# Helical attention: the order of the work within a turn, on four engines

### What does this kernel compute?

```
q = x @ Wq.T + bq;  k = x @ Wk.T + bk;  v = x @ Wv.T + bv      # 16 heads of 8 features
q_hel = einsum('bshd,hed->bshe', qh, Whel) + bhel              # 64 features a head: 32 pairs
k_hel = einsum('bshd,hed->bshe', kh, Whel) + bhel
qn = q_hel's pairs / their length;  kn = k_hel's pairs / their length    # then scrambled
helical = einsum('bhpsc,bhptc->bhst', qn, kn) / 32
dot = einsum('bshd,bthd->bhst', qh, kh) / sqrt(8)
attn = softmax(0.5 * dot + 0.5 * helical)
out = einsum('bhst,bthd->bshd', attn, vh) @ Wo.T + bo
```

### What was edited?

Helical products come first in TensorE's turn and components first in VectorE's. The four groups of turnings of TensorE, sixteen transposes, then stand in one stretch. GpSimd squares the components of turn m in turn m, not a turn later. The clamp of turn m stands at the end of VectorE's turn m, instead of at the head of turn m + 1. Two waits go with it: `attend` waits for the components of a turn one later, and `helical` for the copy of an output one turn older. ScalarE's and SyncE's lists stay as they are.

```diff
 # GpSimd
                     def body(m, k):
-                        q, w = m - 1, m - 4
+                        w = m - 4
                         reached(pool, out_mm, m - 5)
-                        if live(q, TURNS):
-                            squares(q, (k - 1) % 2, 0)
-                            squares(q, (k - 1) % 2, 1)
+                        if live(m, TURNS):
+                            squares(m, k % 2, 0)
+                            squares(m, k % 2, 1)
 # TensorE, attend
-                        pe.wait_ge(comp_ok, min(2 * o + 9, 2 * TURNS) if isinstance(o, int) else 2 * o + 9)
+                        pe.wait_ge(comp_ok, min(2 * o + 11, 2 * TURNS) if isinstance(o, int) else 2 * o + 11)
 # TensorE, helical
-                        reached(pe, out_ok, m - 4)
+                        reached(pe, out_ok, m - 5)
 # TensorE
                         a, o, w = m - 3, m - 4, m - 5
+                        if live(m, TURNS):
+                            helical(m, k)
                         if live(a, TURNS):
                             score(a, (k - 3) % KINDS)
                         if live(w, TURNS):
...
                             turn(o, 0)
                             turn(o, 1)
-                        if live(m, TURNS):
-                            helical(m, k)
-                        if live(o, TURNS):
                             turn(o, 2)
                             turn(o, 3)
 # VectorE
                         r, a, o = m - 1, m - 3, m - 4
-                        if live(r, TURNS):
-                            clamp(r, (k - 1) % 2)
+                        if live(m, TURNS):
+                            components(m, k, 0)
+                            components(m, k, 1)
                         if live(a, TURNS):
                             maximum(a, 0)
                             maximum(a, 1)
...
                             maximum(a, 2)
                             maximum(a, 3)
-                        if live(m, TURNS):
-                            components(m, k, 0)
-                            components(m, k, 1)
                         if live(r, TURNS):
                             units(r, (k - 1) % 2, 0)
                             units(r, (k - 1) % 2, 1)
+                        if live(m, TURNS):
+                            clamp(m, k % 2)
```

### Where does the old version spend its time?

How to read it: one execution, slowest core, us unless ns; L and a number is a source line. 1 busy time by engine, 2 the same in 40 slices (tenths; PEclk the granted TensorE clock), 3 DMA queues, 4 the chain that set the end, 5 groups by cost and what they waited for, 6 DMA issues and landing times. The chain is left out here.

```text
span 4161.6 us, 86593 instructions
## 1 busy us (share of the span) xinstructions
PE 3148.1 (76%) x22928; PEld 2488.1 (60%) x22928; DVE 2622.7 (63%) x8135; ACT 1835.0 (44%) x5245; POOL 1629.5 (39%) x2887
## 2 busy tenths in 40 slices
PE   6999999999994548999996457888885765333177
PEld 5888888888883536777775343555554553222155
DVE  5666666666663365666664252777774456999954
ACT  4555555555552224555552123666664333111023
POOL 2222222222223734444442741444542231666633
PEclk9999999999995779999996777999998787666588
DMA  8200000000001320000001320001111120000003
GB/s 138 31 1 4 4 0 4 4 0 4 4 0 54 90 61 11 3 3 4 3 7 46 91 68 11 27 27 34 35 30 42 32 72 2 1 1 1 1 20 91
DMA packets 159509, 110.79 MB, mean 27 GB/s; under 512 B 24625, under 2 KB 148801, under 8 KB 159105
## 3 DMA queue, kind: packets, MB, share of 16 engines
q1 hardware_dynamic: 145408, 81.46, 8.7%
q0 software_dynamic: 13184, 27.19, 1.9%
q10 hardware_dynamic: 768, 0.53, 0.1%
HBM read 45.86 MB, written 43.87 MB: 22 GB/s over the span
## 5 line engine op out<-in xcount | busy, mean ns | idle before, releaser
L351 POOL TENSOR_TENSOR aa_prob<-aa_prob,aa_inv 128x128 f32<-128x128 f32 (+1 forms) x512 | 248.6, 506 | 918.5 <-DVE aa_inv L567 918.5
L663 POOL TENSOR_TENSOR ab_prob<-ab_prob,ab_inv 128x128 f32<-128x128 f32 (+1 forms) x512 | 248.2, 506 | 334.4 <-DVE ab_inv L819 327.5
L374 PE MATMUL aa_proj<-aa_xs,aa_w 128*128 128x256 f32 x1280 | 362.5, 398 | 13.0 <-DMA aa_w<-in_L_attn_a_W_qkv 11.7
L787 ACT ACTIVATE ab_prob<-ab_ps_score,ab_low 128x128 f32<-128x128 f32 (+1 forms) x512 | 211.5, 424 | 303.6 <-PE ab_ps_turn L721 301.6
L482 ACT ACTIVATE aa_qkv<-aa_proj 128x512 f32<-128x512 f32 x384 | 229.3, 597 | 258.6 <-PE aa_proj L374 197.9
L2262 PE MATMUL dr_bank<-da_rT,da_spread 128*128 (+1 forms) x256 | 96.8, 467 | 242.2 <-ACT dr_RW L2280 234.4
L1792 POOL TENSOR_TENSOR lm_sq<-lm_comp 128x512 f32<-128x512 f32 x128 | 161.2, 1259 | 271.9 <-DVE lm_comp L1958 259.4
L2312 POOL TENSOR_TENSOR dr_toward<-dr_S,XN 128x64 f32<-128x64 f32 x512 | 179.8, 370 | 216.7 <-DVE dr_S L2341 151.6
L374 PEld LDWEIGHTS aa_proj<-aa_xs,aa_w 128*128 128x128 f32 x1280 | 214.1, 191 | 45.2 <-issue 13.2
L540 DVE SCALAR_TENSOR_TENSOR aa_look<-aa_th_look,aa_ahead 128x384 f32<-128x384 f32 x256 | 183.1, 715 | 88.7 <-ACT aa_th_look L488 88.7
L813 DVE TENSOR_REDUCE ab_low<-ab_ps_score 128x1 f32<-128x128 f32 (+1 forms) x512 | 147.5, 351 | 141.2 <-PE ab_ps_score L714 141.2
(11 more groups left out here) (510 smaller groups left out, 9721.0 us busy)
## 6 DMA issues: line engine op xcount, KB each, us to landing
rt_pairs<-rt_empty SPq DMA_DIRECT2D x2, 4615.0 KB, 44.8
lm_feat<-la_qk SPq DMA_DIRECT2D x64, 128.0 KB
rt_slots<-rt_empty SPq DMA_DIRECT2D x2, 2515.5 KB, 44.5
fa_xin<-rt_back SPq DMA_DIRECT2D x8, 512.0 KB, 7.2
fb_xin<-rt_back SPq DMA_DIRECT2D x8, 512.0 KB, 7.3
lm_staged<-la_stack SPq DMA_DIRECT2D x32, 128.0 KB, 2.2
lm_feat<-la_qk SPq DMA_DIRECT2D x256, 8.0 KB
XN<-rt_back SPq DMA_DIRECT2D x8, 512.0 KB, 5.9
```

Source lines behind the costliest of these rows:

```text
L351: ins = nc.gpsimd.tensor_tensor(prob[:, h, a:b], prob[:, h, a:b], inv[:, h, t:t + 1].broadcast_to([P, b - a]), ALU.mult)
L374: ins = nc.tensor.matmul(proj[:, i * SEQ:(i + 1) * SEQ], w[:, m, :], xs[:, k, :], start=True, stop=True)
L663: ins = nc.gpsimd.tensor_tensor(prob[:, h, a:b], prob[:, h, a:b], inv[:, h, t:t + 1].broadcast_to([P, b - a]), ALU.mult)
L787: nc.scalar.activation(prob[:, h, a:b], ps_score[:, h, a:b], ACT.Exp, bias=low[:, h, t:t + 1], accum_out=total[:, h, t:t + 1]).then_inc(ex ...
```

### How fast was the old version?

| | |
|---|---|
| median of 3 executions | 4161.46 us (4160.51 to 4163.69) |
| the profiled execution, own time | 4163.31 us |
| its span, first to last instruction | 4161.6 us |
| mean granted TensorE clock | 0.878 of full speed |
| TensorE busy over the whole span | 76% |
| VectorE, ScalarE, GpSimd busy | 63%, 44%, 39% |
| the phase "lm" | from about 2585 to 3180 us |

### What did the forecast say?

A ring of engines waiting on each other, not TensorE, was taken to set the 8.91 us turn. Gain 71.2 less SyncE's loss 36.3 gave 34.9 us: 4128.4 from the profiled 4163.3, 4126.6 for the median, range 4096 to 4151.

### Did it help?

The kernel now needs 0.85% less time.

The changed kernel takes 4125.43 us (median of 4 executions, 4124.67 to 4126.41), the kernel before 4162.34 in the same comparison. The ratio is 0.9915, with a 95% interval of 0.9903 to 0.9928. The forecast was 4126.6 in a range of 4096 to 4151. The span fell from 4161.6 to 4123.0 us, by 38.6, and all of it in the loop.

The account below looks back on a forecast made before the run.

Parts of the forecast that it names:

- The ring: Helical attention: clamp, inverse root, copy-out, helical products, components and squares wait in a circle, 8.91 us a turn; the change cuts it.
- The new turn: TensorE's turn after the change: helical, score and values' products plus four turnings, 7.78 us, between 7.33 and 8.4.
- the score term: Score products' part of TensorE's new turn, start to start: 1.06 + 1.06 + 1.08 us.
- The gain without SyncE: Helical loop: 63 turns shortened from 8.91 to 7.78 us, 71.2 us gained before SyncE's loss.
- the filling of the loop: Start of the loop, a few turns shorter in waits; counted at nothing.
- SyncE: Its output moves delay staged rows for TensorE's helical products in 22 moving turns: 11 waits, 36.3 us lost, bounds 0 to 42.
- The first wait of a group: TensorE's helical products waiting for staged rows at turn 26, the second group's first such wait: 1.7 us.
- rival 2: TensorE's clock falls at the waits in moving turns, making the change slower: 4240 at half clock throughout; chance 0.06.
- SyncE hidden: Staged rows reach TensorE in time, so all 71.2 us are kept: 4090 us; chance 0.12.
- VectorE's maxima: Maxima stretched by GpSimd's squares beside them, turn up to 8.9 us, about 4170 (4145 at 8.4); chance 0.09.
- The change did what it says: Opposite rival: helical products still wait for something of the same turn, turn stays 8.9 us, 4161; chance 0.03.
- The shared reads: VectorE's unit products beside GpSimd's squares: they shrink to about 0.68 us each when GpSimd is idle; not in the sum.

Follow-up runs that it names:

- experiment 4: Kernel before with same-turn squares and late clamp alone: 4229.38 us, with values' copy ahead of squares 4160.70; changed kernel with squares and clamp as before: 4122.60 us.
- experiment 1: SyncE's output moves issued behind the loop; first to last helical product 474.9 us in the changed kernel (522.5 with them), 560.4 in the kernel before (561.5).
- experiment 2: Changed kernel with SyncE's list written out instead of looped: staging two turns early 4077.40 us, one turn early 4073.92, no lead 4077.69.
- the last run of experiment 4: Changed kernel with squares a turn later and the clamp at the head of VectorE's turn, as before: 4122.60 us, ratio 0.9912.

### Why was the prediction right?

**The ring.** Right: without the copy-out ahead of the helical products TensorE's helical products no longer wait for the inverse root. The parts run singly (experiment 4) show that their place alone cuts it.

**The new turn.** 7.78 was forecast, and 7.65 is the mean. The four turnings take 2.53 from start to the next helical products (2860.13 to 2862.66), where 2.52 were taken from the loop's end. What was too high is the score term: I had 1.06 for each half, start to start, taken from a half that follows a wait; the two halves now run as one block of sixteen and together take 1.93 (2856.12 to 2858.05). That is 0.19 less, which gives the 7.6 of most turns.

**The gain without SyncE.** Forecast 71.2, measured 561.5 - 474.9 = 86.6 (experiment 1). The first eight turns took 63.2 us before and take 53.8 now: 9.4. The other 55 turns were 8.93 in the steady ring and are 7.65: 70.4. The remaining 7 are slow turns that the falls of the clock, like that of the earlier trace rows, made before the change, and that light turns no longer have. The forecast was too low by 15.4. Its 8.91 was the mean of the whole loop before, so the first turns and the slow ones were already in it; the error lies in 63 turns at 7.78. The first eight, counted at 62.2, take 53.8, which is 8.4 less; this is the filling of the loop, which the forecast counted at nothing. The other 55 at 7.65 give 7 more.

**SyncE.** The mechanism, its turns and the number of waits were right. The size was too low: 36.3 forecast and 47.6 measured. Three terms of the sum failed. The first wait of a group was put at 1.7 and is 2.6 to 2.7: turn 26 could start 0.3 earlier than I had, and it started only when its staging was there, 0.8 later than I had (25.8 us after turn 23 began, not 25.0). A light pair is 15.3 and not 15.56, and a pair in the moving half takes 19.6 (2778.02 to 2836.80 are three), so 4.3 a pair are lost, not 3.9. And the argument that a dip of the clock fits into the wait (rival 2) held for all dips but the last of each moving half: behind turn 32 no wait for staging follows that could take it up, and turns 32 and 48 took 10.7 and 10.4 us, 3 more than a light one. With the first wait of 2.7 that gives 2.7 + 3 x 4.3 + 3 = 18.6, and 18.7 was measured.

**The sum.** 86.6 - 47.6 = 39 in the loop against 34.9 forecast. Gain and loss were each too low, by 15 and 11 us, and that their difference came out right within 4 us is luck in part, because these errors balance. The medians of the comparison differ by 36.9, 2.0 more than forecast; that 4126.6 was met within 1.2 owes something to the kernel before, which was 0.9 slower in this comparison than in the one the forecast started from.

**The rivals.** SyncE hidden (4090) did not happen, but nearly became true with a faster list (experiment 2). The clock did fall at the waits, eight times in the moving halves, and came back by itself each time: a turn in those halves took 79.9 / 8 = 10.0, and the change would have lost from 11.3 on. VectorE's maxima were not stretched (1.29 for two). For this rival I had counted seven pairs behind the first wait of a group, and there are eight. The change did what it says.

**The shared reads.** The Trainium skill (SBUF — State Buffer, Who interferes with whom) says that a VectorE instruction with two SBUF inputs contends with a GpSimd instruction that reads SBUF. The runs agree: a unit product takes 0.68 us with GpSimd idle and 1.22 beside the squares before, and maxima, which read PSUM, take 0.68 with GpSimd idle (before) and beside the squares (after). In the new order the stretch cost no time, as the last run of experiment 4 shows. In the old order it may have: GpSimd's squares and sums were in the ring, and they took 4.49 us beside the unit products (2859.38 to 2863.87) against 3.77 without them (2857.85 to 2861.62). That is 0.7 of a turn of 8.9, and no run tests what it was worth.

### What carries over to other kernels?

A step that waits on the far end of a ring should not stand in an engine's list between steps that are ready; put it where its inputs are a turn old. Before moving a consumer to the head of its turn, add up the queue that feeds it, issue by issue: a transfer that comes in time for a consumer late in its turn can be late for the same consumer at its head, and everything behind it in that engine's list then waits too. And when a step is moved, read what stands behind it in the same queue: 0.24 us of a copy behind the moved squares cost 70 us.

### What was not expected of the hardware?

The same transfers cost SyncE 9.73 us a turn when issued from a loop with addresses in registers, and 8.02 written out with constant addresses: 11.5 issues a turn, 0.15 us less for each. Writing the list out makes addresses and wait counts constant and takes away the jump of the loop; no run tells these apart. The written-out list also has longer code, and nothing in these runs was slower for that.

The granted clock fell after a wait as short as 1.35 us in this loop (at turn 28 of the kernel after), and did not fall after one of 2.35 (at turn 30). In the light turns with helical products first, where TensorE idles some 0.3 us a turn, it did not fall once in any run after the loop had filled.
